# A quarter of the transposed adjacency kept in HBM between two graph layers, and two softplus passes on GpSimd

**Profiler page.** How to read it: one execution, slowest core, us unless ns; L and a number is a source line. 1 busy time by engine, 2 the same in 40 slices (tenths; PEclk the granted TensorE clock), 3 DMA queues, 4 the chain that set the end, 5 groups by cost and what they waited for, 6 DMA issues and landing times.

```text
span 3249.3 us, 42552 instructions
## 1 busy us (share of the span) xinstructions
PE 3057.6 (94%) x13504; PEld 1827.7 (56%) x13504; DVE 2776.2 (85%) x2520; ACT 2504.0 (77%) x2956; POOL 796.3 (25%) x600
## 2 busy tenths in 40 slices
PE   4999999999999999999999999999999999999865
PEld 4665555555555655555655555655556555565422
DVE  7988888888888888870169999999999999999987
ACT  5899999999999999993466666667666676666642
POOL 3400000000000000000024444444444444444444
PEclk9999999999999999999999999999999999999978
DMA  7576666666667666665576766667776777667522
GB/s 223 162 207 191 197 197 196 192 199 189 201 195 208 194 197 200 195 179 163 177 247 250 269 254 249 249 241 277 260 248 248 257 267 262 246 242 264 204 90 83
DMA packets 329551, 696.18 MB, mean 214 GB/s; under 512 B 13865, under 2 KB 48178, under 8 KB 313010
## 3 DMA queue, kind: packets, MB, share of 16 engines
q1 hardware_dynamic: 329394, 694.28, 65.2%
HBM read 684.79 MB, written 9.44 MB: 214 GB/s over the span
## 4 chain that ended last, share of the span: by engine, by line
PE 33%; issue 29%; ACT 16%; POOL 12%; DVE 8%; SPq 1%; DMA 1%; ACTq 0%; POOLq 0%; DVEq 0%
PE ps_layer L470 14%; POOL y L783 10%; ACT edge L275 7%; ACT edge L269 7%; PE ps_layer L1123 6%; PE ps_layer L458 6%; PE ps_layer L1109 4%; DVE hs L1057 3%; ACT edge L261 1%; DVE adj_slot L337 1%; PE ps_layer L1158 1%; POOL whole L794 1%; PE ps_layer L1166 1%; DMA adj_slot<-in_adj_dram 1%; SPq L182 0%
## 5 line engine op out<-in xcount | busy, mean ns | idle before, releaser
L470 PE MATMUL ps_layer<-edge,msg 128*128 128x512 f32 x2048 | 939.7, 603 | 34.7 <-DVE yt L349 33.3
L1123 PE MATMUL ps_layer<-whole,h 128*128 128x512 f32 x2048 | 968.7, 596 | 0.0
L946 ACT ACTIVATE whole<-ps_layer 128x512 f32<-128x512 f32 x1024 | 555.9, 594 | 533.9 <-PE ps_layer L1109 533.0
L343 DVE SCALAR_TENSOR_TENSOR edge<-edge 128x2048 f32<-128x2048 f32 x256 | 600.0, 2344 | 156.0 <-ACT edge L275 155.9
L783 POOL TENSOR_TENSOR y<-y,hc 128x1024 f32<-128x1024 f32 x224 | 528.2, 2358 | 780.2 <-DVE hc L1066 779.9
L1057 DVE TENSOR_TENSOR_SCAN hs<-da,state,ps_layer 128x512 f32<-128x512 f32 x512 | 626.1, 1264 | 52.6 <-ACT da L930 44.2
L1109 PEld LDWEIGHTS ps_layer<-ident,adj_slot 128*128 128x128 f32 x4096 | 480.4, 142 | 279.8 <-issue 257.9
L470 PEld LDWEIGHTS ps_layer<-edge,msg 128*128 128x128 f32 x2048 | 376.3, 194 | 420.3 <-issue 418.7
L337 DVE SCALAR_TENSOR_TENSOR adj_slot<-adj_slot 128x2048 f32<-128x2048 f32 x256 | 588.4, 2298 | 17.4 <-DMA adj_slot<-in_adj_dram 16.2
L458 PEld LDWEIGHTS ps_layer<-ident,adj_slot 128*128 128x128 f32 x4096 | 468.0, 143 | 176.0 <-issue 86.3
L1109 PE MATMUL ps_layer<-ident,adj_slot 128*128 128x128 f32 x4096 | 543.9, 277 | 11.3 <-issue 7.6
(11 more groups left out here) (93 smaller groups left out, 1369.4 us busy)
## 6 DMA issues: line engine op xcount, KB each, us to landing
adj_slot<-in_adj_dram SPq DMA_DIRECT2D x512, 1024.0 KB, 5.8
bc_sb<-bc_rows SPq DMA_DIRECT2D x128, 1024.0 KB, 6.4
x_both<-in_x_dram SPq DMA_DIRECT2D x16, 256.0 KB, 6.3
out_dram<-x_both SPq DMA_DIRECT2D x16, 256.0 KB, 6.1
og<-out_dram SPq DMA_DIRECT2D x16, 256.0 KB, 7.0
out_dram<-og SPq DMA_DIRECT2D x16, 256.0 KB, 11.9
bc_rows<-xp SPq DMA_DIRECT2D x16, 64.0 KB, 2.2
b_bc<-in_L_gnn_B_dram SPq DMA_DIRECT2D x1, 512.0 KB, 15.9
```

Source lines behind the costliest of these rows:

```text
L343: nc.vector.scalar_tensor_tensor(out=e, in0=e, scalar=2.0, in1=e, op0=ALU.subtract, op1=ALU.mult).then_inc(expo_done, 1)
L470: ins = nc.tensor.matmul(acc, msg[:, j, :], edge[:, k % EDGES, b * GR:(b + 1) * GR], start=(j == 0), stop=(j == N // P - 1))
L946: nc.scalar.activation(whole[:, k % 2, b, :], bank(b % 2), ACT.Identity).then_inc(kept, 1)
L1123: ins = nc.tensor.matmul(acc, h2[:, j, :], whole[:, k % 2, b, :], start=first, stop=last)
```

**Starting point.**

| | before |
|---|---|
| median of 3 runs | 3257.53 us (3257.5 to 3262.78) |
| profiled execution, its own time | 3251.05 us |
| span of that execution | 3249.3 us |
| PE (TensorE) busy | 3057.6 us, 94% |
| DVE (VectorE) busy | 2776.2 us, 85% |
| ACT (ScalarE) busy | 2504.0 us, 77% |
| POOL (GpSimd) busy | 796.3 us, 25% |
| moved by DMA | 696.18 MB, mean 214 GB/s |

**Computes.**

```python
def reference(x, adj, ...):                 # x 8192x128, adj 8192x8192, float32
    h = relu(layernorm(x))                  # layer 1
    sens = exp(-(1.0 / adj - 1.0) ** 2 / (2.0 * 0.5 * 0.5))
    x = x + where(adj < 1.0, sens, 0.0) @ (h @ W + B)
    h = relu(layernorm(x))                  # layer 2
    g = layernorm(relu(adj @ h @ gcn_w + gcn_b)) * ln_g + ln_b
    xc, z = split(g @ w_in)                 # then a selective scan along the 8192 rows
    u = silu(causal_conv4(xc) + conv_b)
    dtr, B, C = split(u @ w_xp)
    dt = softplus(dtr @ w_dt + b_dt)
    # state of 256 x 16: s[t] = exp(dt[t] * A) * s[t-1] + dt[t] * B[t] * u[t]; ys[t] = s[t] . C[t]
    y = (ys + u * D_skip) * silu(z)
    return x + y @ w_out
```

**Modification.** In layer 1 every fourth step (k = 3, 7, 11, 15, "raw") is turned without its mask. VectorE copies the two PSUM halves to a staging tile, a DMA on the SyncE queue stores that tile in HBM, and VectorE's mask pass reads the staging tile and writes `edge`, from which ScalarE takes the logarithm in one pass. PSUM has a third pair of banks for it, and the masks of the other steps are issued up to two steps ahead. In layer 2 those steps load the stored, already turned tile and multiply from the load slot; their transposes and ScalarE copies are gone. Two of the four VectorE passes of softplus in layer 2 are issued on GpSimd, and the other two stand at other places of VectorE's list.

```diff
+KEEP = 4
+RAWS = K // KEEP
+def raw(k):
+    return k % KEEP == KEEP - 1
...
+        def keep_raw(g, q):
+            n = RAWS * g + q
+            sp.wait_ge(copied, 2 * n + 2)
+            sp.dma_start(rows_turned[g, q], stage[:, q % 2]).then_inc(raw_kept[q % 2], 16)
...
         def logarithm(g, k):
+            if raw(k):
+                act.wait_ge(raw_masked, raw_no(g, k) + 1)
+                e = edge[:, k % EDGES, :]
+                nc.scalar.activation(e, e, ACT.Ln, bias=TINY).then_inc(ln_done, 2)
+                return
...
             for k in range(K):
+                if raw(k):
+                    weigh(g, k - 2)
                 logarithm(g, k)
-                weigh(g, k - 2)
+                if not raw(k):
+                    weigh(g, k - 2)
                 reciprocal(g, k)
...
+        def mask_raw(g, k):
+            c, n = K * g + k, raw_no(g, k)
+            q = k // KEEP
+            after(dve, raw_kept[q % 2], 16 * (RAWS // 2 * g + q // 2))
+            for s in range(2):
+                dve.wait_ge(turned, 2 * c + s + 1)
+                nc.vector.tensor_copy(stage[:, q % 2, s * 2 * BANK:(s + 1) * 2 * BANK], slot_of(g, k, s)
+                                      ).then_inc(copied, 1)
+            after(dve, mm_done, c - EDGES + 1)
+            dve.wait_ge(copied, 2 * n + 2)
+            a = stage[:, q % 2]
+            nc.vector.scalar_tensor_tensor(out=edge[:, k % EDGES, :], in0=a, scalar=1.0, in1=a, op0=ALU.is_lt,
+                                           op1=ALU.mult).then_inc(raw_masked, 1)
+        def masks_ahead(g, k):
+            if k % KEEP in (0, 1):
+                mask(g, k + 1)
+            if k % KEEP == 2 and k + 2 < K:
+                mask(g, k + 2)
+            if k + 2 == K and not (isinstance(g, int) and g == G - 1):
+                mask(g + 1, 0)
...
+        def group(g):
             for k in range(K):
-                mask(g, k)
+                if k % KEEP in (0, 1):
+                    masks_ahead(g, k)
                 if k == LAG + 1:
                     take_y(g - 1)
                 exponent(g, k - 2)
+                if k % KEEP == 2:
+                    masks_ahead(g, k)
+                if raw(k):
+                    mask_raw(g, k)
...
         def turn(g, k):
+            if raw(k):
+                pe.wait_ge(adj_here[k % SLOTS], 16 * (K // SLOTS * g + k // SLOTS + 1))
+            else:
+                pe.wait_ge(masked, plain_no(g, k) + 1)
...
+                    if raw(k):
+                        sp.dma_start(kept_rows, rows_turned[g, k // KEEP]).then_inc(adj_here[k % SLOTS], 16)
+                    else:
+                        sp.dma_start(adj_slot[:, k % SLOTS], adj_v[g, :, :, k * CW:(k + 1) * CW]
+                                     ).then_inc(adj_here[k % SLOTS], 16)
...
+                if k == 14 and prep_in(g):
+                    pool.wait_ge(low_ready, g)
+                    nc.gpsimd.tensor_tensor(low[:, :, :], sig[:, :, :], low[:, :, :], ALU.subtract
+                                            ).then_inc(low_diff, 1)
+                if k == 15 and prep_in(g):
+                    pool.wait_ge(low_diff, g)
+                    pool.wait_ge(soft_ready, g)
+                    nc.gpsimd.tensor_tensor(low[:, :, :], low[:, :, :], zr[:, :, :], ALU.add).then_inc(soft_sum, 1)
...
-                    if product_in(g):
+                    if product_in(g) and not raw(k):
...
-            if (k, last) == (15, False):
-                dve.wait_ge(soft_ready, g)
-                chain(nc.vector.tensor_scalar(low[:, :, :], sig[:, :, :], 1.0, 1.0, ALU.add, ALU.subtract), o + 1)
-                chain(nc.vector.tensor_tensor(low[:, :, :], sig[:, :, :], low[:, :, :], ALU.subtract), o + 2)
-                chain(nc.vector.tensor_tensor(low[:, :, :], low[:, :, :], zr[:, :, :], ALU.add), o + 3)
+            if (k, last) == (14, False):
+                dve.wait_ge(soft_exp, g)
+                nc.vector.tensor_scalar(low[:, :, :], sig[:, :, :], 1.0, 1.0, ALU.add, ALU.subtract
+                                        ).then_inc(low_ready, 1)
+            if (k, last) == (15, True):
+                dve.wait_ge(soft_sum, g)
                 after(dve, da_ready, H * K * (g - 2))
                 nc.vector.scalar_tensor_tensor(out=dt[:, 1 - par], in0=conv[:, :, :], scalar=0.0,
                                                in1=low[:, :, :], op0=ALU.max, op1=ALU.add).then_inc(dt_ready, 1)
...
+            if raw(k):
+                pe.wait_ge(adj_here[k % SLOTS], 16 * (K // SLOTS * g + k // SLOTS + 1))
+                rows = kept_rows[:, b * GR:(b + 1) * GR]
+            else:
+                pe.wait_ge(kept, JB * plain_no(g, k) + b + 1)
+                rows = whole[:, k % 2, b, :]
...
-                    if product_in(g):
+                    if product_in(g) and not raw(k):
                         turn(g, k, b)
```

More of the change, by code:

```diff
@@ L55, with raw_no, plain_no @@
 LN_EXP = "natural_log_exp_and_others"
+KEEP = 4
+RAWS = K // KEEP
+def raw(k):
+    return k % KEEP == KEEP - 1
+def raw_no(g, k):
+    return RAWS * g + k // KEEP
+def plain_no(g, k):
+    return (K - RAWS) * g + (KEEP - 1) * (k // KEEP) + k % KEEP
 def after(eng, sem, count):
@@ L104, with layer1 @@
 NEWTON = 4
-def layer1(nc, ctx, sem, x, adj, w0, b0, out, h2, adj_slot, ident, p, done):
+def layer1(nc, ctx, sem, x, adj, w0, b0, out, h2, adj_slot, ident, p, done, rows_turned):
     adj_v = adj.rearrange("(g r p) c -> g p r c", r=RB, p=P)
@@ L119, in layer1 @@
     edge = sb("edge", [P, EDGES, JB * GR])
+    stage = sb("stage", [P, 2, JB * GR])
     w0_sb = sb("w0_sb", [D, D])
@@ L137, in layer1 @@
     ps = ctx.enter_context(nc.psum_tensor("ps_layer1", [P, 8 * BANK], F32))
-    turn_ps = ps[:, 0:4 * BANK].rearrange("p (s c) -> p s c", s=2)
+    turn_ps = [ps[:, 0:2 * BANK], ps[:, 2 * BANK:4 * BANK], ps[:, 6 * BANK:8 * BANK]]
     acc = ps[:, 4 * BANK:5 * BANK]
@@ L158, in layer1 @@
     masked = sem("masked")
+    copied = sem("copied")
+    raw_masked = sem("raw_masked")
+    raw_kept = [done["raw_kept0"], done["raw_kept1"]]
     turned = done["turned"]
@@ L176, in layer1, with slot_of @@
     own = VARIANCE + NEWTON + 1
+    def slot_of(g, k, s):
+        own_banks = raw(k) and s == 0 and not (isinstance(g, int) and g == 0 and k < K - 1)
+        return turn_ps[2 if own_banks else s]
     def sync(sp):
@@ L206, in sync @@
                 p["load"](sp)
+            if k in (8, 12):
+                keep_raw(0, (k - 8) // 4)
         sp.wait_ge(msg_ps, K // 2)
@@ L215, in sync @@
                     keep_rows(g - 1)
+                if k in (0, 4):
+                    keep_raw(g - 1, 2 + k // 4)
+                if k in (8, 12):
+                    keep_raw(g, (k - 8) // 4)
         fetch_rows(G - 1)
+        keep_raw(G - 1, 2)
+        keep_raw(G - 1, 3)
     def keep_last_rows(sp):
@@ L268, in logarithm @@
                 act.wait_ge(turned, 2 * c + s + 1)
-                nc.scalar.activation(edge[:, k % EDGES, s * 2 * BANK:(s + 1) * 2 * BANK], turn_ps[:, s, :],
+                nc.scalar.activation(edge[:, k % EDGES, s * 2 * BANK:(s + 1) * 2 * BANK], slot_of(g, k, s),
                                      ACT.Ln, bias=TINY).then_inc(ln_done, 1)
@@ L286, in scalar @@
                 relu_turned(k - MESSAGES_AT)
+            if raw(k):
+                weigh(0, k - 2)
             logarithm(0, k)
-            if k >= 2:
+            if k >= 2 and not raw(k):
                 weigh(0, k - 2)
@@ L384, in norm_group @@
             nc.vector.tensor_scalar(h2[:, bass.ds(RB * g, RB), :], rows, 0.0, None, ALU.max).then_inc(h2_ready, 1)
+        mask(0, 0)
         for k in range(K):
-            mask(0, k)
-            if k >= 2:
+            if k < 2:
+                masks_ahead(0, k)
+            else:
                 exponent(0, k - 2)
+                masks_ahead(0, k)
+            if raw(k):
+                mask_raw(0, k)
             if k < 4:
@@ L400, in vector @@
                 add_bias(k - MESSAGES_AT)
-        with dve.Fori(1, G) as g:
+        def group(g):
             for k in range(K):
-                mask(g, k)
+                if k % KEEP in (0, 1):
+                    masks_ahead(g, k)
                 if k == LAG + 1:
@@ L414, in vector @@
                     norm_group(g - 1)
+        with dve.Fori(1, G - 1) as g:
+            group(g)
+        group(G - 1)
         exponent(G - 1, K - 2)
@@ L450, in turn @@
         def turn(g, k):
-            c = K * g + k
-            pe.wait_ge(masked, c + 1)
-            for s in range(2):
-                after(pe, ln_done, 2 * c + s - 1)
+            c, n = K * g + k, raw_no(g, k)
+            first = isinstance(g, int) and g == 0
+            if raw(k):
+                pe.wait_ge(adj_here[k % SLOTS], 16 * (K // SLOTS * g + k // SLOTS + 1))
+            else:
+                pe.wait_ge(masked, plain_no(g, k) + 1)
+            for s in range(2):
+                if raw(k) and s == 0 and first and k == K - 1:
```

(69 more changed lines are left out.)

**Estimate beforehand.** The prediction took ScalarE to bound layer 1 and VectorE layer 2. It summed 3257 + 45 lost in layer 1 - 72 gained in layer 2 = 3230 us, range 3175 to 3290.

**After the run.** New time over old: 1.0434, so slower.

| | before | after |
|---|---|---|
| median | 3257.69 us (3257.5 to 3262.78, 4 runs) | 3399.71 us (3398.65 to 3403.87, 4 runs) |
| profiled execution, its own time | 3251.05 us | 3399.93 us |
| span of that execution | 3249.3 us | 3398.0 us |

The ratio is 1.0434, with a 95% interval of 1.0416 to 1.0452: slower.

A forecast was written before the change was run, and what follows sets the result against it.

The forecast's parts named there:

- 45 us lost in layer 1: Layer 1: a loss put at 3 us a group, 45 us over the layer.
- 72 gained in layer 2: Layer 2: 37 us from two passes fewer, 20 us from fewer decay waits, some 15 us at its start.
- ScalarE sets the pace in layer 1: Layer 1: ScalarE is busy 972.8 of 980 us, 5.50 us a step, 88 us a group of 16.
- VectorE has about 10 us a group to spare: Layer 1: VectorE waits 115 us for the reciprocal, 10.4 us a group; four raw steps take all of it.
- the price of the copies: Layer 1, every fourth step: two 128x1024 copies out of PSUM cost VectorE 2.3 to 2.7 us.
- the chain of reciprocal, copies and mask ahead of the logarithm: Layer 1 raw steps: 7 us of VectorE work against about 7.3 us of ScalarE work; loss 3 us a group.
- the group's row work: Layer 1: a group's row work falls into the same VectorE queue, inside the loss of 3 us a group.
- The gain at the start of layer 2: Layer 2, first group and mostly the second: a quarter fewer transposes and copies, worth some 15 us.
- 37 us for two VectorE passes fewer a group: Layer 2: VectorE sets the pace; two passes of 1.225 us go, 2.45 us a group, 37 us over 15 groups.
- half of the waits for ScalarE's decays: Layer 2: ScalarE loses 16 copies of 0.594 us a group; about half of 45 us of waiting goes, 20 us.
- GpSimd has room for the two passes: Layer 2: GpSimd, busy 633 of 1550 us, has room for two more passes.
- The way to a slower kernel that the prediction named: Layer 1: VectorE's chain stalls ScalarE in all four raw steps, 7 us a group, 105 us: 3290 us; slower had chance 0.29.

**Why the prediction was wrong.**

The prediction was 3230 us, faster, from 45 us lost in layer 1 and 72 gained in layer 2. Measured were 3399.7 us, against 3257.7 before: 183 us lost in layer 1 and 35 gained in layer 2. The main cause of the slowdown is the place of one VectorE copy in layer 1. `take_y`, which empties the bank that the next group's product needs, stands in VectorE's list behind the work of a new raw step (one step in four, turned without its mask): two copies out of PSUM, the raw step's mask, and the mask of a later step, together 6.9 us; before the change one mask of 2.3 us stood ahead of it. TensorE stands for 6.9 us in every group, and ScalarE, which sets the pace, stands behind it. With only that copy moved ahead of them the kernel took 3287.9 us: 112 of the 142 us came back.

- That ScalarE sets the pace in layer 1 and VectorE has about 10 us a group to spare was right (a group took 86.8 us, where 88 was counted), and so was the price of the copies, 2.3 to 2.7 us a step (2 x 1.22 measured).
- That the chain of reciprocal, copies and mask ahead of the logarithm, with the group's row work in the same queue, costs 3 us a group, 45 us in all, was right but for `take_y`: with `take_y` moved, a group took 89.7 us against 86.8 before, 2.9 us more and 43 us over 15 groups, and ScalarE's only wait was the one for the raw mask, 2.8 us a group. With the mask pass left out as well it was 86.6 us, and the kernel took 3236.3 us. The 3 us were set, not added up from rows, so that they fit so closely is in part luck; how much of them is the chain and how much VectorE's load, no run separates.
- The step that failed is the one that treated the group's row work (`take_y`, normalisation) as mere time in VectorE's queue, inside those 3 us. It asked how much VectorE has to do, and not who waits for the instruction that is pushed back. `take_y` takes 0.68 us, but it releases TensorE; with 6.9 us of other work ahead of it its place cost 6.8 us a group, 103 us. Before the change the same wait was there, 2.3 us a group, and ScalarE hardly felt it (6.1 us over a stretch of 980 us).
- The first group of layer 1 wasn't in the sum. It lost 37 us. The trace shows part of it: VectorE's mask of step 4 now stands ahead of raw step 3's copies, it waits 16.7 us for its load, and TensorE stands 24.8 us for the copies. No run isolated this; without the mask pass and with `take_y` moved, 20 us of it were left.
- The gain at the start of layer 2, 15 us from fewer transposes and copies, was right (14.9).
- Layer 2's other two terms were 37 us for two VectorE passes fewer a group and 20 us for half of the waits for ScalarE's decays (45 us of them were read from a row that has 40.6); together 57 us over 15 groups, of which 15 came. The second failed step is the 37 us. With the two passes back on VectorE the 15 groups took 1486.3 us, 20.7 fewer than before the change, which is about what the decays were to bring; with the passes on GpSimd they took 1492.2, so moving them gained nothing there, and 1.5 us over the whole of layer 2. GpSimd's passes bring its others next to VectorE passes that also read two SBUF tiles: softplus's last pass rose from 1.23 to 2.95 us, 16 products a group by 56 ns each, and at its new place the first softplus pass waits 1.0 us for ScalarE. That GpSimd has room for the two passes was read from its busy share, which doesn't show when two engines block each other.
- The way to a slower kernel that the prediction named, ScalarE stalled in all four raw steps of a group for 7 us, 105 us in all, had the right stage; but these stalls cost 43 us, and the rest came from the wait that the prediction didn't see.

**What to carry to other kernels.**

Work put into an engine's list delays everything behind it: before adding some, go through the next instructions of that list and ask for each which engine it releases, above all the short one that frees an accumulator for the engine that feeds the bottleneck. A busy share that stays the same (VectorE 858 of 980 us before and after) while the bottleneck's falls (ScalarE 973 to 879) meant here that engines waited for each other in turn; the list of waits, with their number and the longest, showed the one that came once in each group and led to the instruction. Before a pass goes to an idle GpSimd, see which VectorE passes over two SBUF tiles will run beside it: here two passes of 1.23 us a group moved there brought 1.5 us in all.

**What the runs showed of the hardware.**

A pass of VectorE over two SBUF tiles (128x1024, float32) that starts half a microsecond behind one of GpSimd took 2.94 us and not 1.23, and GpSimd's 128x2 copy behind it 1.18 and not 0.2. The scans and the products that read one input from PSUM kept their mean times (1265 ns against 1264, 1233 against 1232). TensorE's products were slow after a stop: the eight behind each of the fifteen stops of 6.9 us took 5.08 to 6.75 us, where the next eight, behind no stop, took 3.60. So a stop cost TensorE 1.5 to 3.2 us beyond its length, and the length did not set this alone: behind the stops of 4.6 us, in the kernel without the raw masks, the eight took 6.6 us, and behind those of 2.3 us before the change 3.67 to 5.37. TensorE's granted clock over that stretch of layer 1 was 0.95 after the change, 0.98 before and 1.00 where it no longer stood.
